# Attention probabilities: an fp16 split ahead of the transpose, and the transpose by a crossbar DMA instead of TensorE

**Trace summary.** One profiled execution on the slowest core, in us unless ns is written; L12 is line 12 of the kernel. 1 busy time (PEld: TensorE's weight loads), 2 busy tenths in 40 slices (PEclk: granted clock), 3 DMA queues, 4 the chain that ended last, 5 costly groups with the idle time before them and its releaser, 6 DMA issues.

```text
span 1650.4 us, 26869 instructions
## 1 busy us (share of the span) xinstructions
PE 1471.4 (89%) x8458; PEld 828.1 (50%) x8458; DVE 1051.5 (64%) x2138; ACT 854.2 (52%) x1951; POOL 633.2 (38%) x967
## 2 busy tenths in 40 slices
PE   4988999999999665687788989899999999999978
PEld 2444555555555323345554444455555555555544
DVE  4444667776767686688987333366666566666655
ACT  3222566665665342556665444466665566665531
POOL 2322554554554330034424322254454445444300
PEclk9999999999999876889999999999999999999989
DMA  6000110101100123100011000010001000100030
GB/s 243 26 26 1 52 52 26 51 28 48 51 25 14 60 46 141 64 1 1 1 67 63 25 26 0 0 52 27 26 25 51 25 25 25 51 25 30 1 58 27
DMA packets 44144, 65.44 MB, mean 40 GB/s; under 512 B 16249, under 2 KB 17913, under 8 KB 43570
## 3 DMA queue, kind: packets, MB, share of 16 engines
q1 hardware_dynamic: 42594, 64.04, 11.9%
q10 hardware_dynamic: 1488, 0.59, 0.1%
HBM read 63.58 MB, written 1.05 MB: 39 GB/s over the span
## 4 chain that ended last, share of the span: by engine, by line
PE 75%; DVE 13%; ACT 5%; issue 4%; POOL 2%; DMA 1%; DVEq 0%; ACTq 0%; POOLq 0%
PE PS L591 13%; PE PS L592 12%; PE PS L593 12%; PE PS L802 12%; PE PS L760 9%; PE PS L817 7%; DVE arena L1648 3%; PE PS L823 2%; PE PS L608 2%; PE PS L766 2%; ACT arena L1163 1%; POOL arena L1328 1%; PE PS L639 1%; DVE arena L1629 1%; PE PS L927 1%
## 5 line engine op out<-in xcount | busy, mean ns | idle before, releaser
L591 PE MATMUL PS<-arena 128*128 128x512 f16 (+6 forms) x1164 | 432.0, 373 | 37.4 <-DVE arena L1779 15.6
L592 PE MATMUL PS<-arena 128*128 128x512 f16 (+6 forms) x1164 | 432.2, 373 | 0.0
L593 PE MATMUL PS<-arena 128*128 128x512 f16 (+6 forms) x1164 | 431.8, 373 | 0.0
L1163 ACT ACTIVATE arena<-PS 128x512 f16<-128x512 f32 (+1 forms) x320 | 217.9, 681 | 304.5 <-PE PS L760 304.0
L1648 DVE TENSOR_TENSOR arena<-PS,arena 128x512 f16<-128x512 f32 (+1 forms) x320 | 253.4, 792 | 127.5 <-ACT arena L1163 126.5
L1399 POOL TENSOR_SCALAR arena<-arena 128x512 f32<-128x512 f32 (+1 forms) x320 | 249.7, 780 | 0.1
L802 PE MATMUL PS<-arena 128*128 128x512 f16 x960 | 237.7, 379 | 0.0
L760 PE MATMUL PS<-arena 128*128 128x128 f32 x1536 | 223.9, 275 | 12.1 <-DVE arena L1648 9.6
L760 PEld LDWEIGHTS PS<-arena 128*128 128x128 f32 x1536 | 183.7, 142 | 65.2 <-DVE arena L1648 21.6
L1328 POOL TENSOR_TENSOR arena<-arena 128x512 f16<-128x512 f32 (+2 forms) x144 | 177.1, 1241 | 77.1 <-ACT arena L1088 41.7
L591 PEld LDWEIGHTS PS<-arena 128*128 128x128 f16 (+3 forms) x1164 | 116.2, 100 | 173.7 <-issue 45.7
(11 more groups left out here) (198 smaller groups left out, 1788.3 us busy)
## 6 DMA issues: line engine op xcount, KB each, us to landing
arena<-x_wq SPq DMA_DIRECT2D x16, 1024.0 KB, 5.4
arena<-x_wo SPq DMA_DIRECT2D x16, 1024.0 KB, 5.4
arena<-ctx SPq DMA_DIRECT2D x2, 2048.0 KB, 10.4
arena<-x_wk SPq DMA_DIRECT2D x2, 2048.0 KB, 12.6
arena<-x_wv SPq DMA_DIRECT2D x2, 2048.0 KB, 17.5
arena<-f_up SPq DMA_DIRECT2D x1, 4096.0 KB, 13.8
arena<-f_down SPq DMA_DIRECT2D x1, 4096.0 KB, 24.2
arena<-f_base SPq DMA_DIRECT2D x2, 1024.0 KB, 5.2
```

The source lines that it names most:

```text
L591: pe.matmul(ps, lh, rh, start=first, stop=False)
L592: pe.matmul(ps, lh, rl, start=False, stop=False)
L593: return pe.matmul(ps, ll, rh, start=False, stop=last)
L1163: act.activation(PT[0][:, g % 2, :, h * P:(h + 1) * P], PSflat[:, bank * 512:bank * 512 + a.keys].rearrange("p (c k) -> p c k", k=P), ACT. ...
```

**Starting point.**

- time, median of 3 runs: 1650.74 us (1649.38 to 1651.5)
- profiled execution, span: 1650.4 us
- TensorE (PE) busy: 1471.4 us, 89%
- VectorE (DVE) busy: 1051.5 us, 64%
- ScalarE (ACT) busy: 854.2 us, 52%
- GpSimd (POOL) busy: 633.2 us, 38%
- the chain that ended last: PE 75%, of which the transposes of probabilities (line 760) 9% of the span; DVE 13%
- line 760, PE: 1536 matmuls, 223.9 us busy
- DMA queue of SyncE: 64.04 MB, packets in 11.9% of the 16 engines' span

**Task.**

```python
# x: (2, 256, 512), ctx: (2, 512, 512); 32 query heads, 8 key/value heads of width 128
def _L0_xattn_ref(query, key, value, mask, wq, wk, wv, wo, curr_seq_pos):
    q, k, v = heads(query @ wq), heads(key @ wk), heads(value @ wv)   # cut: reshape, repeat of k and v
    q, k = _apply_rope(q, pos), _apply_rope(k, pos)
    raw = jnp.einsum('bhqd,bhkd->bhqk', q, k) / scale                 # 512 keys
    attn = jax.nn.softmax(raw + mask, axis=-1)
    out = jnp.einsum('bhqk,bhkd->bhqd', attn, v)
    return out @ wo

def _L3_xattn_ref(latents, context, Wq, Wk, Wv, Wo, q_norm_w, k_norm_w):
    kv = jnp.concatenate([context, latents], axis=1)                  # 512 + 256 keys
    q, k, v = heads(latents @ Wq), heads(kv @ Wk), heads(kv @ Wv)
    q, k = rms_norm(q, q_norm_w), rms_norm(k, k_norm_w)
    probs = jax.nn.softmax(jnp.einsum('bhgqd,bhkd->bhgqk', q, k) * scale, axis=-1)
    out = jnp.einsum('bhgqk,bhkd->bhgqd', probs, v)
    return out @ Wo
```

**Change tried.** In L0 and L3, GpSimd now writes the high half of the normalised tile (fp16, into a buffer `split` of four tiles), and VectorE writes the low half beside it, from the probabilities in SBUF. SyncE then issues one transposing DMA to a tile, which writes both halves, transposed, into `PT`; TensorE waits for the four DMAs of a group (`landed`) before the first values step. The transposes on TensorE and ScalarE's writes from PSUM are gone for these tiles; the units' transposes stay. In L3 the buffer of probabilities has two tiles instead of four. SyncE's program is unrolled, and the weight loads stand between the transposing DMAs.

```diff
@@ -262,10 +263,10 @@
             early = Region(r.at)
             m.wkv = [early.pair("w" + x, [P, NC, G * P]) for x in "kv"]
             m.stage_kv = [early.take("s" + x, [P, NC, G * P], F32) for x in "kv"]
-            m.prob = r.take("prob", [P, 4, a.keys], F32)
-            m.PT = r.pair("PT", [P, 2, a.chunks, W4])
+            m.split = r.take("split", [P, 4, 2, a.keys], F16)
+            m.PT = r.take("PT", [P, 2, 2, a.chunks, W4], F16)
             if a is A0:
-                m.masked = r.take("masked", [P, 4, a.keys], F32)
+                m.prob = r.take("prob", [P, 4, a.keys], F32)
                 m.wo = r.pair("wo", [P, 2 * HG, D])
                 m.at_wq = r.at
                 m.wq = r.pair("wq", [P, NC, W4])
...
@@ -283,6 +284,9 @@
                 m.wq = [r.take("wqh", [P, NC, W4], F16), wql]
                 late = Region(common_end)
             m.Q, m.O = late.pair("Q", [P, HG, NT * P]), late.pair("O", [P, HG, P])
+            if a is A3:
+                m.prob = late.take("prob", [P, 2, a.keys], F32)
+                assert late.at <= after_ctx
 
             m.xn = [m.wo[t // 2][:, HG + t % 2 * 2:HG + t % 2 * 2 + 2, :].rearrange("p a n -> p (a n)").bitcast(F32)
                     for t in range(NT)]
...
         S0 = AttentionSems(sem, A0.name)
+        landed = [sem("landed%d" % h) for h in range(HG)]
+        landed_before = {A0: 0, A3: 4 * G}
...
@@ -512,19 +518,46 @@
             sp.wait_ge(s.cv_klo, NC)
             sp.wait_ge(s.cv_vhi, NC)
             sp.wait_ge(s.cv_vlo, NC)
-            wq = w["q"].rearrange("(c p) n -> p c n", p=P)
-            wo = w["o"].rearrange("(h p) n -> p h n", p=P)
-
-            def load(g, first):
-                if not first:
-                    sp.wait_ge(s.cv_lo, 8 * g)
-                sp.dma_start(m.stage, wq[:, :, bass.ds(g * W4, W4)]).then_inc(s.ld_w, 16)
-                sp.wait_ge(s.cv_lo, 8 * g + 4)
-                sp.dma_start(m.stage, wo[:, bass.ds(g * HG, HG), :]).then_inc(s.ld_w, 16)
-
-            load(0, True)
-            with sp.Fori(1, G) as g:
-                load(g, False)
+            sp.dma_start(m.stage, query_weights(w, 0)).then_inc(s.ld_w, 16)
+            sp.wait_ge(s.cv_lo, 4)
+            sp.dma_start(m.stage, output_weights(w, 0)).then_inc(s.ld_w, 16)
+            sp.wait_ge(s.cv_lo, 8)
+            sp.dma_start(m.stage, query_weights(w, 1)).then_inc(s.ld_w, 16)
+
+        def query_weights(w, g):
+            return w["q"].rearrange("(c p) n -> p c n", p=P)[:, :, g * W4:(g + 1) * W4]
+
+        def output_weights(w, g):
+            return w["o"].rearrange("(h p) n -> p h n", p=P)[:, g * HG:(g + 1) * HG, :]
+
+        def turn_probabilities(sp, a, m, s, w, last_loads):
+
+
+            def slot(i, n, first, units, tail):
+                if units and not tail and n == 6:
+                    sp.wait_ge(m.s.cv_lo, 8 * (i + 1) + 4)
+                    sp.dma_start(m.stage, output_weights(w, i + 1)).then_inc(m.s.ld_w, 16)
+                if units and not tail and n == 16 and i + 2 < G:
+                    sp.wait_ge(m.s.cv_lo, 8 * (i + 1) + 8)
+                    sp.dma_start(m.stage, query_weights(w, i + 2)).then_inc(m.s.ld_w, 16)
+                if not first and not units and not tail and n == 2:
+                    last_loads()
+                prev = None if (first and n < 2) or (tail and n >= 2) else a.back(i, n - 2, units, tail)
+                if prev and prev[1] == "tile":
+                    j, _, k = prev
+                    g, h = divmod(k, HG)
+                    sp.wait_ge(s.probs_lo, 16 * j + k + 1)
+                    if h == 0 and 4 * j + g >= 2:
+                        sp.wait_ge(s.valued, 4 * j + g - 1)
+                    sp.dma_start_transpose(
+                        m.PT[:, g % 2, :, :, h * P:(h + 1) * P].rearrange("p x c k -> p (x c) k"),
+                        m.split[:, h].rearrange("p x k -> p (x k)")).then_inc(landed[h], 16)
+
+            for i in range(a.bodies):
+                for n in range(a.n):
+                    slot(i, n, i == 0, i < a.bodies - 1, False)
+            for n in range(2):
+                slot(a.bodies, n, False, False, True)
 
         @block.sync
...
-            load_attention(sp, A0, M0, {k: T["x0_w" + k] for k in "qkvo"}, lambda: None, rest)
-            sp.wait_ge(M0.s.cv_lo, 8 * G)
-            sp.dma_start(packed, dram_rows(T["f0_w"])).then_inc(ld_f0, 16)
-            sp.dma_start(blocks, dram_rows(T["f0_s"])).then_inc(ld_f0, 16)
+            def packed_weights():
+                sp.wait_ge(M0.s.cv_lo, 8 * G)
+                sp.dma_start(packed, dram_rows(T["f0_w"])).then_inc(ld_f0, 16)
+                sp.dma_start(blocks, dram_rows(T["f0_s"])).then_inc(ld_f0, 16)
+
+            weights0 = {k: T["x0_w" + k] for k in "qkvo"}
+            load_attention(sp, A0, M0, weights0, lambda: None, rest)
+            turn_probabilities(sp, A0, M0, S0, weights0, packed_weights)
             sp.wait_ge(x_done, XD[0])
...
@@ -738,34 +779,26 @@
                 prev = None if first and n < a.lag else a.back(i, n - a.lag, units, tail)
                 if tail and n >= a.lag:
                     prev = None
-                if prev:
-                    q = n - a.lag
-                    old = None
-                    k = q - (2 if a.ring == 4 else 1)
-                    step = 2 if a.ring == 4 else 1
-                    while k >= (0 if first else -a.n) and not old:
-                        old = a.back(i, k, units, tail)
-                        k -= step
-                    if old and old[1] == "tile":
-                        pe.wait_ge(s.probs_lo, 16 * old[0] + old[2] + 1)
-                    elif old:
-                        pe.wait_ge(m.s.un_lo, NT * (old[0] + 1) + old[2] + 1)
-                    elif m is not None and q == 0:
-                        pe.wait_ge(m.s.un_lo, NT)
-                    bank = turn_bank(a, q)
+                if prev and a is not A2:
                     j, kind, k = prev
-                    if kind == "tile":
-                        pe.wait_ge(s.normed, 16 * j + k + 1)
-                        for c in range(a.chunks):
-                            last = pe.transpose(PSflat[:, bank * 512 + c * P:bank * 512 + (c + 1) * P],
-                                                s.prob[:, k % 4, c * P:(c + 1) * P], ident)
-                        last.then_inc(s.turned, 1)
-                    else:
+                    if kind == "unit":
+                        pe.wait_ge(m.s.un_lo, NT * (j + 1) + k)
                         pe.wait_ge(unit_ready, NT * (j + 1) + k + 1)
                         for h in range(HG):
-                            last = pe.transpose(PS[:, bank, h * P:(h + 1) * P],
+                            last = pe.transpose(PS[:, BANK_T, h * P:(h + 1) * P],
                                                 work[0][:, k % 2, h * P:(h + 1) * P], ident)
                         last.then_inc(m.s.un_tp, 1)
+                elif prev:
+                    j, _, k = prev
+                    q = n - a.lag
+                    bank = BANK_T + q % 2
+                    old = None if first and q < 2 else a.back(i, q - 2, units, tail)
+                    if old:
+                        pe.wait_ge(s.probs_lo, 16 * old[0] + old[2] + 1)
+                    pe.wait_ge(s.normed, 16 * j + k + 1)
+                    for c in range(a.chunks):
+                        last = pe.transpose(PS[:, bank, c * P:(c + 1) * P], s.prob[:, k % 4, c * P:(c + 1) * P], ident)
+                    last.then_inc(s.turned, 1)
                 for j, g, step in a.group_steps(i, n, first, tail):
                     V(pe, j, g, step)
 
@@ -790,14 +823,13 @@
             def steps(pe, j, g, step):
                 b = g // 2
                 count = 4 * j + g + 1
-                PT = [x[:, g % 2] for x in m.PT]
+                PT = [m.PT[:, g % 2, x] for x in range(2)]
                 if step <= 3:
                     if step == 1:
-                        pe.wait_ge(s.probs_hi, 16 * j + HG * g + HG)
+                        for h in range(HG):
+                            pe.wait_ge(landed[h], 16 * (landed_before[a] + count))
                         if not (isinstance(j, int) and j == 0 and g == 0):
                             pe.wait_ge(s.o_lo, count - 1)
-                    if step == 3:
-                        pe.wait_ge(s.probs_lo, 16 * j + HG * g + HG)
                     for c in range(a.chunks):
                         last = pe.matmul(PS[:, BANK_O, :], m.V[step == 2][:, tile_of(b, c), bass.ds(j * P, P)],
                                          PT[step == 3][:, c, :], start=step == 1 and c == 0,
@@ -1154,28 +1186,30 @@
                 prev = None if (first and n < a.lag) or (tail and n >= a.lag) else a.back(i, n - a.lag, units, tail)
                 if prev:
                     j, kind, k = prev
-                    bank = turn_bank(a, n - a.lag)
-                    if kind == "tile":
+                    if a is A2:
```

(64 more changed lines are left out.)

**Forecast.** The prediction took TensorE to set the pace in both attentions. 140 us of removed transposes less 60 us of losses (45 DMA waiting, 15 smaller buffer) gave 80 us gained: 1570 us, between 1518 and 1720.

**Outcome.** New time over old: 1.0088, so slower.

The changed kernel takes 1663.91 us (median of 4 runs, 1662.91 to 1668.77) against 1650.45 us: ratio 1.0088, 95% interval 1.0074 to 1.0102. It is slower by 0.9%, clear of the noise and not the way the prediction forecast, though inside its range of 1518 to 1720 us.

A forecast was written before the change was run, and what follows sets the result against it.

The forecast's parts named there:

- The removed work: TensorE's transposes leave the chain: 56 us in the first attention and 84 us in the last, 140 us in all.
- The DMA's wait: Before the first values step: landing takes 3.5 to 4.5 us, about half of 64 groups wait 1 to 2 us, some 45 us.
- The strongest way to a slower kernel that was named: Transposing DMA takes 8 us a tile, each of 64 groups waits about 5 us, kernel takes 1830 us; slower 0.33.
- None of them comes to bind by busy time: Engines beside TensorE in both attentions: none becomes the limit; VectorE goes to about 82% in the first, 78% in the last.
- a smaller buffer: Last attention: two probability buffers instead of four put VectorE's low half ahead of the next exponential, holding scores back some 15 us.
- VectorE keeps one operation per tile: Both attentions: VectorE still does one operation per tile for the low half, reading SBUF instead of PSUM; no added cost given.

**Why the prediction was wrong.**

- **The removed work was about right.** By the chain of waits 56 us and 84 us of TensorE's transposes went; yet the kernel went from 1650.45 to 1663.91 us. So by this estimate 140 us were gained and 153 us lost. TensorE's busy time fell from 1471.4 to 1365.4 us only, but to 1337.1 us, 134 us less, in the fastest variant of the changed kernel (all three remedies of the next point), which has the same matmuls.

- **The main cause: the transposes were also the time in which the other engines did their part.** TensorE's idle time rose by 117 us: over the whole kernel it now waits 57.5 us for landed tiles and 53.4 us for ScalarE's copy of the values, where that copy had cost it 4.6 us. The rest of the 153 us is mostly busy time: the same matmuls took 28 us longer than in the fastest variant, some of it at a lower clock. When three remedies were put in one after the other, the time fell from 1663.91 us to 1606.16 us (values and projection steps one slot later, so that TensorE again has work while the DMA runs), to 1585.10 us (VectorE's low half read from an idle PSUM bank, hence of other data, so that it no longer holds up GpSimd) and to 1559.70 us (projection steps one more slot later): 104 of the 153 us.

- **The DMA's wait was sized about right.** The prediction estimated 3.5 to 4.5 us to landing and some 45 us of waiting. The median was 3.1 us for a tile of the first attention (256 KB) and 3.7 us for one of the last (384 KB), 1.23 and 1.43 us of it in SyncE's issuing; the waits were 57.5 us, 30 of them for 64 groups. With the transposing DMAs left out, and the values steps waiting for the low halves instead, the kernel took 1611.08 us, 53 us less. The strongest way to a slower kernel that was named, 8 us for a tile, did not come (only the slowest took that long); the kernel was slower by another way.

- **The step that failed: the other engines were put at no cost, because "None of them comes to bind by busy time".** The sum had 60 us of losses, 45 for the DMA and 15 for a smaller buffer, and nothing for VectorE, GpSimd and ScalarE. VectorE, forecast at about 80%, was busy for 71% of the stretch from 390 to 520 us and GpSimd for 61%, so neither is full, and yet TensorE waits for them. As the slots stand in the code, the low half waits for GpSimd's high half (28.5 us between 200 and 560 us), the next maximum stands behind the low half, the exponential behind the maximum, the copy of the values behind the exponential, and TensorE's projection behind the copy (27.7 us). Before, the low half came a slot later, behind TensorE's transposes and ScalarE's write. The order of the slots in the code shows this; busy shares don't.

- **"VectorE keeps one operation per tile" hid a price.** With the probabilities in SBUF instead of PSUM the low half, now also another operation, went from 684 to 975 ns in the first attention and from 956 to 1136 ns in the last; in the first attention GpSimd's one-column operation went from 195 to 416 ns and its 512-column addition from 1270 to 1767 ns. Read from an idle PSUM bank the low half took 738 ns and the two others 194 and 1268 ns, and the kernel 1630.70 us, 33 us less. The Trainium skill, in "SBUF — State Buffer", section "Who interferes with whom", says that a VectorE instruction with two SBUF inputs contends with a GpSimd instruction that reads SBUF. These numbers agree.

- **A term was missing: the cover between values and projection.** Between the last values step and the projection TensorE had the scores and a tile's transposes to do, 0.65 us and 0.44 us in the first attention; ScalarE's copy takes 0.58 us and stands behind an exponential of 0.72 us. Without the transposes the projection waits. With the high half moved to ScalarE, and so one more operation ahead of that copy, the kernel took 1694.24 us, 30 us more. Projection steps one more slot later brought 25 us where the other two remedies were in, and 5 us where the low half still read SBUF.

- **Open.** 49 us of the 153 were not won back by any run. The trace of the kernel with all three remedies shows where most of them sit: TensorE's idle time is still 43 us above the kernel before's, and before the scores and the other products of three matmuls, which share a line, it is 76.9 us instead of 37.4. The line is from the page; the two behind it are waits in the last attention (1040 to 1460 us), for the exponential that frees a score bank and for VectorE:

```profile
L636 PE MATMUL PS<-arena 128*128 128x512 f16 (+6 forms) x1164 | 434.9, 375 | 76.9 <-ACT arena L1216 21.2
```
```profile
PE PS L636 <- ACT arena L1216: 12.5, 21, 1.8
PE PS L636 <- DVE arena L1555: 10.7, 15, 1.2
```

  There the exponential must also wait for the low half two tiles back, since the buffer of probabilities has two tiles instead of four; the prediction gave this 15 us. In the changed kernel (1130 to 1580 us) ScalarE did wait for that low half, 57 times and 106.6 us in all, but TensorE waited only 1.2 us for the exponential: behind the other two waits it hardly shows. What two more buffers would bring was not run.

**What to carry to other kernels.**

Work taken from the engine that sets the pace is gained only as far as what it covered has room elsewhere: list, for each wait of that engine, what it does between the request and the wait, and subtract the removed work from it. If a split or a cast moves its source from PSUM to SBUF, look whether GpSimd reads SBUF at that time. A transpose given to a DMA may want its consumer a stage later in the same change: here one number, the lag of the values steps, turned 0.9% slower into 2.5% faster.

**What the runs showed of the hardware.**

- The transposing DMA moved 256 KB in SBUF in 3.1 us and 384 KB in 3.7 us (medians, issue to landing), beside 2.1 us for a plain store of 256 KB to HBM. 1.23 us of the 3.1 us are issuing. The Trainium skill, "Advanced Engine Details and Errata", section "X-Bar Transpose (TRN2)", calls transposing DMAs as fast as regular ones; here the whole took longer than the nearest plain one.
- TensorE's wait was followed by a slower stretch. Three stretches of the changed kernel (us; PE, PEld, DVE, ACT, POOL; clock; DMA; GB/s):

```profile
303.50:306.70 3.20, 0.88 (x5) 0.20 (x2) 1.84 (x6) 0.81 (x2) 1.71 (x3) 0.96 0.69 122
306.70:310.00 3.30, 3.28 (x10) 1.49 (x11) 0.72 (x5) 0.81 (x2) 0.86 (x2) 0.52 1.05 309
310.00:313.70 3.70, 3.70 (x21) 1.80 (x20) 2.01 (x6) 1.39 (x3) 1.28 (x2) 1.00 0.58 110
```

  After 2.3 us of waiting for the DMA the granted clock is 0.52 for 3.3 us, the lower of the two levels (1.2 GHz), and matmuls follow each other at 0.43 us instead of 0.22 us. Over 200 to 520 us the mean clock was 0.97 against 1.00 before: by an estimate from these two figures 3% of 320 us, at most some 10 us of the loss.
